# Convolution's shared product: bias added by a bf16 matmul, copied out of PSUM by ScalarE

### What is the reference?

```python
h = einsum('btd,du->btu', windows_of_5(x), W) + b          # L0_tok_W, L0_tok_b
h = h + attn(layernorm(h), w_qkv, w_out, b_out, gamma, beta)  # inner layernorm and residual too
h = h + top1_expert_ffn(layernorm(h), Wr, br, W1, b1, W2, b2)
```

### What does the change do?

The token bias is split once, at the start, into three bf16 parts that lie in rows 0, 32 and 64 of a zeroed tile. In each row of x TensorE adds them to the shared product by one bf16 matmul with ones. ScalarE copies the product from PSUM to `common` when the whole convolution is done, and VectorE's addition of the bias is gone.

```diff
 # VectorE, setup
+            v.memset(tok_b_rows[:], 0.0).then_inc(s_fill, 1)
...
             v.tensor_tensor(tok_w_sum[:], tok_w_sb[:, 0:4:2, :], tok_w_sb[:, 1:4:2, :], ALU.add).then_inc(s_w_sum, 1)
+            for n in range(2):
+                whole = tok_b_rest[:, n - 1, :] if n else tok_b_sb[:]
+                v.tensor_copy(tok_b_part[:, n, :], whole).then_inc(s_bias_split, 1)
+                dve.wait_ge(s_bias_split, 2 * n + 1)
+                v.tensor_copy(tok_b_rows[32 * n:32 * n + 1, :], tok_b_part[32 * n:32 * n + 1, n, :])
+                v.tensor_tensor(tok_b_rest[:, n, :], whole, tok_b_part[:, n, :], ALU.subtract).then_inc(s_bias_split, 1)
+                dve.wait_ge(s_bias_split, 2 * n + 2)
+            v.tensor_copy(tok_b_rows[64:65, :], tok_b_rest[64:65, 1, :]).then_inc(s_bias_rows, 1)
             phase_differences(Row(0, 0))
 # VectorE, tokens(b)
                 wait(dve, base_part, b.lag(2), per=2)
-                v.tensor_tensor(common[0:HALF], ps[0:HALF, M1, 2 * D:3 * D], tok_b_sb[0:HALF], ALU.add).then_inc(common_sb, 1)
                 wait(dve, common_sb, b)
 # ScalarE
+            def common_copy(b):
+                wait(act, conv_ps, b)
+                wait(act, h_sb, b.lag(1))
+                a.copy(common[0:HALF], ps[0:HALF, M1, 2 * D:3 * D]).then_inc(common_sb, 1)
...
             xT_copy(Row(0, 0))
+            common_copy(Row(0, 0))
 # ScalarE, filling step
                         v_copy(i.lag(1))
+                    common_copy(i.lag(-1))
                     residual(i)
 # ScalarE, full step
+                    if hd == 5 and i.lag(-1).live():
+                        common_copy(i.lag(-1))
                     if hd == 5 and r.live():
                         z3T_copy(r)
 # TensorE, conv(b, 0)
                     taps(xT[:, b.r % 2, :], TIN // 2, [tok_w_sum[:, 0, :], tok_w_sum[:, 1, :], even[2]], 2 * D)
+                    if isinstance(b.k, int) and b.n == 0:
+                        pe.wait_ge(s_ones_bf, 1)
+                        pe.wait_ge(s_bias_rows, 1)
+                    mm(ps[0:HALF, M1, 2 * D:3 * D], ones_bf[0:65, 0:HALF], tok_b_rows[:], start=False, stop=True,
+                       skip_group_check=True)
```

More of the change, by code:

```diff
@@ L85, in build @@
         common = sb("common", [128, D])
+        tok_b_rest = sb("tok_b_rest", [128, 2, D])
+        tok_b_part = sb("tok_b_part", [128, 2, D], BF16)
+        tok_b_rows = sb("tok_b_rows", [65, D], BF16)
         b_out_sb = sb("b_out_sb", [1, D])
@@ L212, in build @@
         s_w_sum, xD_sb, common_sb = sem("s_w_sum"), sem("xD_sb"), sem("common_sb")
+        s_bias_split, s_bias_rows, s_ones_bf = sem("s_bias_split"), sem("s_bias_rows"), sem("s_ones_bf")
         s_ones = sem("s_ones")
@@ L471, in _ @@
             g.memset(causal[:], 0.0)
-            g.memset(ones_bf[:], 1.0)
+            g.memset(ones_bf[:], 1.0).then_inc(s_ones_bf, 1)
             g.memset(neg_half[:], -0.5)
@@ L788, in _ @@
             v.memset(blank[:, IDCOL:REC].bitcast(I32), NO_TOKEN).then_inc(s_fill, 1)
-            dve.wait_ge(s_fill, 4)
+            dve.wait_ge(s_fill, 5)
             v.memset(V[:, :, :, :, HD:HD + 1], 1.0).then_inc(s_fill, 1)
```

### What does the profiler show before the change?

How to read it: one execution, slowest core, us unless ns; L and a number is a source line. 1 busy time by engine, 2 the same in 40 slices (tenths; PEclk the granted TensorE clock), 3 DMA queues, 4 the chain that set the end, 5 groups by cost and what they waited for, 6 DMA issues and landing times.

```text
span 540.1 us, 17004 instructions
## 1 busy us (share of the span) xinstructions
PE 457.7 (85%) x4265; PEld 386.1 (71%) x4265; DVE 426.4 (79%) x1604; ACT 341.2 (63%) x910; POOL 404.7 (75%) x800
## 2 busy tenths in 40 slices
PE   4668899999999999999999999998789866667660
PEld 3456688888888888888888888887676655455540
DVE  6356888998999999999999999998866767477560
ACT  1242678777787887788877788877736632454430
POOL 5321467988888888998898999899746777577774
PEclk9997999999999999999999999999958965698885
DMA  3043555464554444544445544444505334755520
GB/s 88 0 126 97 159 160 160 128 168 128 146 147 129 126 126 144 145 143 129 135 121 145 150 135 125 135 123 116 150 26 145 84 91 134 195 154 149 150 73 13
DMA packets 63366, 67.50 MB, mean 125 GB/s; under 512 B 35139, under 2 KB 54351, under 8 KB 63314
## 3 DMA queue, kind: packets, MB, share of 16 engines
q1 hardware_dynamic: 56402, 53.92, 36.3%
q0 software_dynamic: 6336, 12.47, 6.9%
q10 hardware_dynamic: 576, 0.53, 0.3%
HBM read 40.46 MB, written 26.48 MB: 124 GB/s over the span
## 4 chain that ended last, share of the span: by engine, by line
PE 61%; DVE 10%; issue 8%; DMA 6%; SPq 5%; DVEq 4%; POOL 3%; ACT 3%; POOLq 0%; ACTq 0%
PE ps L1216 10%; PE ps L1244 5%; PE ps L1295 5%; PE ps L1282 5%; SPq L418 5%; DMA K<-splits 4%; PE ps L1268 4%; PE ps L1270 4%; PE ps L1399 4%; DVEq L332 3%; PE ps L1266 3%; PE ps L1410 3%; PE ps L1251 2%; PE ps L1284 2%; PE ps L1319 2%
## 5 line engine op out<-in xcount | busy, mean ns | idle before, releaser
L839 DVE TENSOR_REDUCE nmax<-ps 126x3 f32<-126x378 f32 x256 | 136.6, 545 | 17.8 <-PE ps L1270 15.3
L612 ACT ACTIVATE P<-ps 126x378 f32<-126x378 f32 x256 | 123.4, 483 | 39.5 <-PE ps L1284 38.8
L505 POOL TENSOR_SCALAR_AFFINE_SELECT P<-P 126x252 f32<-126x252 f32 x256 | 104.9, 420 | 37.3 <-ACT P L612 34.0
L571 POOL DMA_INDIRECT out_dram<-y,tile_in x70 | 70.2, 1002 | 26.0 <-issue 17.2
L563 POOL DMA_INDIRECT bins<-rec,slot x64 | 67.0, 1046 | 17.8 <-issue 12.5
L1282 PE MATMUL ps<-Q,K 99*126 99x252 bf16 x256 | 72.8, 285 | 0.0
L1270 PE MATMUL ps<-causal,ident_bf 126*126 126x252 bf16 x256 | 72.3, 282 | 0.0
L1268 PE MATMUL ps<-K,Q 96*126 96x252 bf16 x256 | 72.1, 282 | 0.0
L1266 PE MATMUL ps<-K,Q 96*126 96x126 bf16 x256 | 60.3, 235 | 11.8 <-DMA K<-splits 8.9
L1399 PE MATMUL ps<-tT,expert 128*128 128x128 f32 x140 | 38.2, 362 | 27.8 <-DVE expert L1058 23.4
L1284 PE MATMUL ps<-Q,K 99*126 99x126 bf16 x256 | 56.3, 220 | 0.0
(11 more groups left out here) (176 smaller groups left out, 1318.4 us busy)
## 6 DMA issues: line engine op xcount, KB each, us to landing
splits<-parts SPq DMA_DIRECT2D x96, 126.0 KB, 2.4
Q<-splits SPq DMA_DIRECT2D x96, 126.0 KB
K<-splits SPq DMA_DIRECT2D x96, 126.0 KB
tile_in<-bins SPq DMA_DIRECT2D x70, 129.0 KB, 2.4
xt<-in_x_dram SPq DMA_DIRECT2D x32, 128.0 KB, 2.9
out_dram<-y,tile_in POOLq DMA_INDIRECT x70, 2.5
experts<-in_L_ffn_W_dram SPq DMA_DIRECT2D x2, 512.0 KB
bins<-rec,slot POOLq DMA_INDIRECT x64
```

The source lines that it names most:

```text
L505: g.affine_select(out=diag, in_=diag, compare_op=ALU.is_ge, fill=0.0, base=0, pattern=[[0, 2], [1, HALF]], channel_multiplier=-1).then_inc ...
L571: g.indirect_dma_start(out.rearrange("b t u -> (b t) u"), bass.IndirectOffsetOnAxis(ap=tile_in[:, t % RING, IDCOL:REC].bitcast(I32), axis= ...
L612: a.activation(P[0:HALF, hd, :], ps[0:HALF, TRN + hd % 2, 0:TRI], ACT.Exp).then_inc(exp_sb, 1)
L839: v.tensor_reduce(nmax[0:HALF, b.r % 2, :, 0, hd], ps[0:HALF, NAT + hd % 2, 0:TRI].rearrange("p (c s) -> p c s", c=3), AX.X, ALU.max, nega ...
```

### What were the times without the change?

| | before |
|---|---|
| median of 3 runs | 540.33 us (538.69 to 543.21) |
| profiled execution, own time | 541.9 us |
| its span | 540.1 us |
| mean granted TensorE clock | 0.927 |
| busy: PE / DVE / ACT / POOL | 457.7 / 426.4 / 341.2 / 404.7 us |
| 0 to 15 us: PE, DVE, ACT busy | 6.69, 9.27, 2.22 us; clock 1.00 |
| 115 to 345 us: PE, DVE, ACT busy | 226.67, 214.70, 182.23 us of 230; clock 1.00 |
| 345 to 400 us: PE, DVE, ACT busy | 49.28, 45.31, 39.14 us of 55; clock 0.93 |
| 400 to 540 us: PE, DVE, ACT busy | 90.36, 84.13, 58.77 us of 140; clock 0.77 |
| VectorE's `common` (L877) | 32 times, 282 ns median, 12.4 to 364.6 us |

### What happened to the run time?

Change in run time: +3.0%.

The changed kernel takes 558.6 us (median of 6 runs, 554.23 to 561.88) against 542.66 us before (6 runs): a ratio of 1.0295, 95% interval 1.0246 to 1.0344. A second set of 4 runs gave 556.22 us and 1.0286 (1.0199 to 1.0373). It is slower, by 15.9 us in the first set (the interval is 13 to 19 us) and 15.3 us in the second; the forecast was 543.0 us. The ratios in this document leave out two runs that were over 1.5% longer than the fastest of their kernel (555.73 us with z3T copied first, 551.03 us with the later split); the medians include them.

The account below looks back on a forecast made before the run. The prediction took TensorE to bound the kernel where the change acts. Matmul 1.6, ScalarE's copies 0.3, setup 0.9 and filling steps 0.3, less 0.5 at the end, made 2.6 us more: 543.0 us, between 539.5 and 547.5 us.

Parts of the forecast that it names:

- VectorE's 0.28 us per row: Full steps: the VectorE time removed from each row lies beside TensorE's path, so it gives nothing.
- ScalarE's new copy holds z3T back: ScalarE in full steps: z3T, held behind the new copy, still ends just ahead of the logits; at most 0.3 us in all.
- The bf16 matmul: TensorE in roughly 27 full steps: 0.06 us added to the chain each, 1.6 us in all, which can't be hidden.
- The setup: Before the first row: VectorE's extra small operations and TensorE's wait for the bias rows, about 0.9 us later.
- the filling steps: Early steps: ScalarE's copy replaces VectorE's sum one for one, with 0.1 us for the matmul at each; 0.3 us.
- VectorE gives back 0.5 us at the end: Last steps, where TensorE idles more: VectorE's relief gives back perhaps 0.5 us.
- The strongest way to the other side: ScalarE's crowded stretch doesn't fit, TensorE waits 0.3 us in 27 steps: 8 us more, 551 us; slower by over 1%, chance 0.18.

Follow-up runs that it names:

- the later split: Against the changed kernel with z3T copied ahead of the shared product: VectorE makes the first row's differences ahead of splitting the bias; 546.52 us, ratio 1.0079.

### Why was the prediction wrong?

The main cause of the measured outcome is an order of two instructions on ScalarE. The change put a copy that can only start when the convolution has ended in front of one (z3T, the transposed input of the router) whose data had been ready for over a microsecond. TensorE needs z3T out of its PSUM bank before it can write the next transposes there, right behind the convolution, and so it stopped in every full step: 11.895 us a step instead of 11.495, 9.0 us over the 26 steps from the 6th row to the last. (The step is the mean of the last 15, in one profiled execution of each kernel.) With only these two copies exchanged the step was 11.496 us and the kernel took 546.07 us, against 542.24 before and 558.6 changed; with the copy alone ahead of z3T, no matmul and no splitting of the bias, the step was 11.907 us and the kernel took 550.89 us, and with the two copies exchanged in that kernel as well it took 541.66 us, against 540.93 before.

Point by point:

- *TensorE bounds the full steps, and VectorE's 0.28 us per row give nothing.* Right. With VectorE relieved, z3T copied first and neither matmul nor splitting, the kernel's time was 1.0013 of that before (0.9966 to 1.006), and its full steps were not shorter but 0.06 us longer (11.553 us).
- *ScalarE's new copy holds z3T back, but z3T still ends near 249.9 us, just ahead of the logits (the router's matmuls, which read it); no more than 0.3 us in all.* This is the step that failed. The times of the copies were fair: z3T was to end 0.65 us after the convolution and ended 0.56 us after it. But the instruction they were held against was the wrong one. The logits are z3T's reader; the first instruction that waits for the copy is `c_transpose`, the transposes of the attention output into the same bank. In the kernel before they started 0.45 us after the convolution, behind the score matmuls and 0.37 us ahead of the logits, and so ahead of the time that was forecast for z3T's end. In the changed kernel they start 0.70 us after it. The cost was 0.40 us in each of the last 15 steps and 9.0 us over 26, not 0.3 us in all.
- *The bf16 matmul adds 0.06 us to each full step, 1.6 us, and can't be hidden.* The duration was right (0.06 us in the chain), the cost wrong: with the matmul, and z3T copied first, a step takes 11.496 us, against 11.495 before; with VectorE making the copy it takes 11.491 us. A chain that names TensorE without a break had a wait of about that length in it, for ScalarE's normalised rows, at the transposes a little behind the matmul (0.35 us in the chain before, 0.29 us with the matmul). Here the small addition ahead of that wait was free.
- *The setup costs 0.9 us, the filling steps 0.3 us.* The setup was about right: the first row's `h` came 1.17 us later (13.93 us against 12.76). By the 6th row the delay was 2.0 to 2.3 us in three executions with the new setup and the matmul, so 0.8 to 1.2 us for the steps between, where 0.3 was forecast. In the changed kernel's first profiled execution it was 6.2 us. The extra is TensorE's slower rate lasting to 44 us instead of 32. The same code did it in one execution and not in another, so it is not charged to the change.
- *VectorE gives back 0.5 us at the end.* Nothing like it was seen: from the last row's `h` to the end it took 175.2 us before and 175.0 us with the change and z3T copied first.
- *The strongest way to the other side: z3T or zT comes 0.3 us late in each of 27 steps, 551 us.* That is what happened for z3T (not for zT), at up to 0.40 us a step. It was given a chance of 0.18. The code of `c_transpose` waits for z3T of the row before; that wait, held against where these transposes stand in the profile before, pointed to it without a run.

The Trainium skill, "Perfetto Trace Analysis", section "Tensor Engine Instruction (MATMUL, LD_WEIGHTS)", says that ScalarE, VectorE and GpSimd execute strictly first in, first out. The trace agrees: ScalarE stood idle for 1.18 us at the new copy, with z3T's input ready behind it.

What stays open: the changed kernel with z3T first is 0.75% slower than before over its runs (about 4 us), while its profiled execution is 1.4 us longer; setup and filling steps account for 2.3 us at the 6th row, and the rest was not traced to a place. Nor was it settled what part of the time that the changed kernel loses behind the last row (2.0 us in one profiled execution, 1.0 us in the other) belongs to the change.

### What carries over to other kernels?

When an instruction is put into the queue of an engine with idle time, the question is not whether its duration fits, but what its own wait holds up: list what stands behind it until its input arrives, and for each the first instruction anywhere that waits for it, the one that reuses a buffer as well as the one that reads the data. Put a late-fed instruction behind the ones that are ready. In a chain that looks unbroken, compare each piece with the same piece in steps where it is shortest; what it has over that may be slack, into which small work fits.

### What did the runs show of the hardware?

At the start TensorE's matmuls take about twice the time that they take later, while the granted clock in the records reads full. The four projections of a row (L1270 in the changed kernel) took 2.06 us at 35.49 us in one execution and 1.13 us at 34.84 us in another of the same code; the stretch from 30 to 45 us of each:

```profile
30.00:45.00 15.00, 11.33 (x45) 9.55 (x44) 4.09 (x12) 5.01 (x14) 2.73 (x7) 1.00 0.40 111
```
```profile
30.00:45.00 15.00, 9.35 (x57) 7.79 (x56) 5.34 (x17) 7.06 (x18) 5.08 (x14) 1.00 0.47 132
```

The columns are the stretch and its length, busy time (and count) of PE, PEld, DVE, ACT and POOL, then the granted clock, 1.00 in both, the DMA share and GB/s. In such a stretch the rate is read from the durations of like groups. Before it, TensorE had been busy 16.13 and 16.10 of the 25 us from 5 to 30 us, so its busy time did not foretell the difference. The Trainium skill, "TensorE: Matmul & The Clock Gate", section "Part 1: The HAM clock gate (the "warmup" mystery)", says that the number of slow matmuls at the start differs between runs of the same kernel. The two executions agree: in one the durations halve at about 32 us, in the other after 44 us, and the fourth row's `h` starts at 40.80 and at 44.65 us. Two profiled executions that differ by under 1% should be compared row by row before either is explained. So should a single odd step: in the kernel in which VectorE makes the copy, TensorE waited 2.08 us for a late load of K, the granted clock was 0.51 from 118 to 125 us, right behind it, and the step took 16.45 us, where the other kernels took 11.7 to 12.7.

A ScalarE copy of 126 by 128 from PSUM has a duration of 0.27 us, but the next instruction starts 0.16 us after its start (248.88 and 249.04 us in a full step of the changed kernel): when ready work stands behind it, such a copy takes up less of the queue than its duration.
